# Logistic function from a tangent, and a new order of four engines' queues in a fused attention and expert kernel

**Profiler page.** One profiled execution on the slowest core, in us unless ns is written; L12 is line 12 of the kernel. 1 busy time (PEld: TensorE's weight loads), 2 busy tenths in 40 slices (PEclk: granted clock), 3 DMA queues, 4 the chain that ended last, 5 costly groups with the idle time before them and its releaser, 6 DMA issues.

```text
span 553.8 us, 12088 instructions
## 1 busy us (share of the span) xinstructions
PE 512.8 (93%) x4010; PEld 349.8 (63%) x4010; DVE 418.1 (75%) x1141; ACT 358.9 (65%) x1120; POOL 331.4 (60%) x480
## 2 busy tenths in 40 slices
PE   1999978988999698999999999999999999999997
PEld 1555535544565466677656677666776666777886
DVE  4488788999998787877878778788787888784031
ACT  2577677877767566877767777677776776874000
POOL 0112358988999535766556666555665555764195
PEclk9999999999999999999999999999999999999999
DMA  8997230023300403534334353333433434423772
GB/s 241 266 363 238 49 67 11 11 43 65 83 2 3 104 8 78 120 75 108 87 79 104 78 118 78 88 95 78 103 92 87 96 78 74 109 40 84 234 250 67
DMA packets 75963, 56.10 MB, mean 101 GB/s; under 512 B 28288, under 2 KB 74240, under 8 KB 75776
## 3 DMA queue, kind: packets, MB, share of 16 engines
q1 hardware_dynamic: 68752, 45.51, 29.7%
q0 software_dynamic: 6144, 9.44, 10.2%
q10 hardware_dynamic: 1008, 0.39, 0.3%
HBM read 38.82 MB, written 13.34 MB: 94 GB/s over the span
## 4 chain that ended last, share of the span: by engine, by line
PE 66%; DVE 19%; ACT 4%; POOL 4%; issue 3%; DMA 3%; SPq 0%; DVEq 0%; ACTq 0%
PE psum L1334 14%; PE psum L1345 10%; PE psum L1424 8%; PE psum L1313 5%; PE psum L1314 5%; PE psum L1315 5%; PE psum L1365 4%; PE psum L1273 4%; DVE small L1087 3%; DVE queries L1004 3%; POOL work L509 2%; PE psum L1204 2%; PE psum L1280 2%; PE psum L1375 2%; DVE work L996 2%
## 5 line engine op out<-in xcount | busy, mean ns | idle before, releaser
L509 POOL TENSOR_SCALAR work<-work,small 128x32 f32<-128x32 f32 (+15 forms) x224 | 111.0, 504 | 113.5 <-DVE small L1093 113.1
L760 ACT ACTIVATE work<-psum,small 128x512 f32<-128x512 f32 (+3 forms) x256 | 132.1, 526 | 12.6 <-DVE small L1087 11.6
L1087 DVE TENSOR_REDUCE small<-psum 128x2 f32<-128x832 f32 (+15 forms) x128 | 92.4, 722 | 35.9 <-PE psum L1317 33.6
L1334 PE MATMUL psum<-constants,work 128*128 128x128 f32 x640 | 96.3, 280 | 5.0 <-POOL work L509 3.7
L1334 PEld LDWEIGHTS psum<-constants,work 128*128 128x128 f32 x640 | 69.2, 141 | 33.3 <-issue 16.4
L1345 PE MATMUL psum<-work,values 128*64 128x256 f32 x640 | 80.8, 381 | 2.5 <-DVE work L1104 1.9
L1273 PE MATMUL psum<-work 128*128 128x512 f16 x320 | 79.0, 379 | 1.2 <-ACT queries L606 1.2
L768 ACT ACTIVATE work<-psum 128x512 f32<-128x512 f32 (+3 forms) x128 | 56.1, 438 | 35.2 <-PE psum L1334 34.9
L1104 DVE COPY work<-psum 128x512 f32<-128x512 f32 (+3 forms) x128 | 62.1, 485 | 17.3 <-PE psum L1334 15.1
L1313 PE MATMUL psum<-keys_t,queries 128*128 128x448 f16 (+15 forms) x256 | 69.9, 279 | 2.5 <-DVE queries L1004 1.4
L1314 PE MATMUL psum<-keys_t,queries 128*128 128x448 f16 (+15 forms) x256 | 69.9, 279 | 0.0
(11 more groups left out here) (141 smaller groups left out, 948.9 us busy)
## 6 DMA issues: line engine op xcount, KB each, us to landing
work<-in_L_ffn_w_gate_dram SPq DMA_DIRECT2D x32, 192.0 KB, 2.8
work<-in_L_ffn_w_up_dram SPq DMA_DIRECT2D x32, 192.0 KB, 3.6
work<-in_L_ffn_w_down_dram SPq DMA_DIRECT2D x32, 192.0 KB, 3.9
moe_sums<-queries SPq DMA_DIRECT2D x1, 4224.0 KB, 20.2
work<-moe_sums SPq DMA_DIRECT2D x8, 512.0 KB, 7.6
queries<-in_L_attn_h_dram SPq DMA_DIRECT2D x4, 512.0 KB, 12.1
queries<-in_L_attn_w_o_dram SPq DMA_DIRECT2D x2, 1024.0 KB, 17.2
token_rows<-work SPq DMA_DIRECT2D x1, 2048.0 KB, 8.1
```

The costliest lines, as they stand in the source:

```text
L509: pool.tensor_scalar(x, x, rinv[:, g % 4, s:s + 1], 1.0, ALU.mult, ALU.mult).then_inc(s_nrm[s], 1)
L760: ins = act.activation(PR[g % 4][:, s, 0:n], bank[:, 2 * (g % 2) + s, 0:n], ACT.Exp, bias=nmax[:, g % 4, s:s + 1], accum_out=sums[:, g % 4 ...
L1087: dve.tensor_reduce(nmax[:, g % 4, :], bank[:, x:x + 2, 0:keys(t)], AX.X, ALU.max, negate=True)\
L1334: ins = pe.transpose(bank[:, 4 + s, k * P:(k + 1) * P], PR[g % 4][:, s, k * P:(k + 1) * P], ident)
```

**Starting point.**

| | before |
|---|---|
| median of 3 runs | 555.17 us (553.41 to 556.66) |
| the profiled execution | 555.63 us |
| its span | 553.8 us |
| TensorE busy | 512.8 us, 93% |
| VectorE busy | 418.1 us, 75% |
| ScalarE busy | 358.9 us, 65% |
| GpSimd busy | 331.4 us, 60% |
| granted TensorE clock | 1.00 in all stretches |
| chain of waits | TensorE 66%, VectorE 19%, ScalarE 4%, GpSimd 4% |

**Computes.**

```python
attn = jnp.einsum('bhqd,bhkd->bhqk', q_full, k_full) * scale
attn = jnp.where(causal[None, None], attn, -jnp.inf)
attn_weights = jax.nn.softmax(attn, axis=-1)
out = jnp.einsum('bhqk,bhkd->bhqd', attn_weights, v)
...
gate = jnp.einsum('ech,ehf->ecf', xb, w_gate)
up = jnp.einsum('ech,ehf->ecf', xb, w_up)
hmid = jax.nn.silu(gate) * up
yb = jnp.einsum('ecf,efh->ech', hmid, w_down).reshape(E * CAP, h)
...
x = x + attention(xn) + experts(xn)
```

**Change tried.** The expert's logistic function is taken as (tanh(x/2)+1)/2: one tanh on ScalarE and two fused steps on VectorE, where four were. TensorE's queue has the scores of two units in a row, ahead of the transposes of unit g+1. ScalarE copies the attention product of the round before ahead of its first transposed half. VectorE takes the reciprocals, and GpSimd the scalings, of units g+4 and g+5 earlier in their queues; GpSimd's add of the expert rows comes after one scaling more.

```diff
--- before.py
+++ after.py
@@ -221,7 +221,7 @@
         XB = [xb0[:, :], lot(R_W)]
         Y = [lot(H) for _ in range(2)]
         XBT = lot(H).rearrange("p (c n) -> p c n", c=NC)
-        EG, D1, RG, GR, HM = (lot(F) for _ in range(5))
+        EG, GR, HM = (lot(F) for _ in range(3))
         HMT = lot(P)
         assert at[0] <= rows_at
         at[0] = rows_at
@@ -545,18 +545,20 @@
             pool.wait_ge(s_qt, 4 * NB)
             fetch(1, 1)
             pool.wait_ge(s_moe0, 16)
+            norm(1)
 
             for p in range(PAIRS):
                 g = 4 * p
-                norm(g + 1)
                 norm(g + 2)
                 if 0 < p < PAIRS - 1:
                     fetch((p + 1) % 4, p + 1)
                 norm(g + 3)
+                if p + 1 < PAIRS:
+                    norm(g + 4)
                 if p > 0:
                     add_rows((p - 1) % 4, p - 1)
                 if p + 1 < PAIRS:
-                    norm(g + 4)
+                    norm(g + 5)
             add_rows((PAIRS - 1) % 4, PAIRS - 1)
 
 
@@ -780,7 +782,7 @@
                     act.activation(XBT.rearrange("p c n -> p (c n)"), bank[:, 7, 0:H], ACT.Copy).then_inc(s_xbt, 1)
                 if f == 1:
                     act.wait_ge(s_f, g + 1)
-                    act.activation(EG, bank[:, 7, 0:F], ACT.Exp, scale=-1.0).then_inc(s_eg, 1)
+                    act.activation(EG, bank[:, 7, 0:F], ACT.Tanh, scale=0.5).then_inc(s_eg, 1)
                 if f == 2:
                     act.wait_ge(s_f, g + 1)
                     act.activation(HMT[0:F, :], bank[0:F, 7, 0:P], ACT.Copy).then_inc(s_hmt, 1)
@@ -797,10 +799,10 @@
             for p in range(PAIRS):
                 g, more = 4 * p, p + 1 < PAIRS
                 exps(g + 2)
+                if p > 0:
+                    o_high(2 * p - 1)
                 pt_out(g)
                 experts(g)
-                if p > 0:
-                    o_high(2 * p - 1)
                 pt_out(g + 1)
                 exps(g + 3)
                 experts(g + 1)
@@ -1115,13 +1117,11 @@
                 if f == 1:
 
                     dve.wait_ge(s_eg, p + 1)
-                    dve.tensor_scalar(D1, EG, 1.0, None, ALU.add).then_inc(s_hd, 1)
-                    dve.wait_ge(s_hd, p * 3 + 1)
-                    dve.reciprocal(RG, D1).then_inc(s_hd, 1)
-                    dve.wait_ge(s_hd, p * 3 + 2)
-                    dve.tensor_tensor(GR, bank[:, 7, 0:F], RG, ALU.mult).then_inc(s_hd, 1)
-                    dve.wait_ge(s_hd, p * 3 + 3)
-                    dve.tensor_tensor(HM, bank[:, 7, F:2 * F], GR, ALU.mult).then_inc(s_hm, 1)
+                    dve.scalar_tensor_tensor(out=GR, in0=EG, scalar=1.0, in1=bank[:, 7, 0:F], op0=ALU.add, op1=ALU.mult)\
+                        .then_inc(s_hd, 1)
+                    dve.wait_ge(s_hd, p + 1)
+                    dve.scalar_tensor_tensor(out=HM, in0=GR, scalar=0.5, in1=bank[:, 7, F:2 * F], op0=ALU.mult,
+                                             op1=ALU.mult).then_inc(s_hm, 1)
                 if f == 3:
                     dve.wait_ge(s_f, g + 1)
                     after(dve, s_add, p * 16 - 16)
@@ -1141,32 +1141,34 @@
             row_max(2)
             recip(1)
             pt_out(0)
+            recip(2)
 
             for p in range(PAIRS):
                 g, more = 4 * p, p + 1 < PAIRS
                 if 0 < p < PAIRS - 1:
                     indices((p + 1) % 4, p + 1)
-                recip(g + 2)
+                if p > 0:
+                    o_low(2 * p - 1)
                 row_max(g + 3)
                 pt_out(g + 1)
-                if p > 0:
-                    o_low(2 * p - 1)
                 if more:
                     row_max(g + 4)
                 recip(g + 3)
                 experts(g + 1)
                 pt_out(g + 2)
+                if more:
+                    recip(g + 4)
                 o_low(2 * p)
                 if more:
                     row_max(g + 5)
                 pt_out(g + 3)
                 if more:
-                    recip(g + 4)
                     row_max(g + 6)
                 experts(g + 3)
                 if more:
                     recip(g + 5)
                     pt_out(g + 4)
+                    recip(g + 6)
             o_low(UNITS // 2 - 1)
 
             def finish(j):
@@ -1395,9 +1397,9 @@
             for p in range(PAIRS):
                 g, more = 4 * p, p + 1 < PAIRS
                 scores(g + 3)
-                probs_t(g + 1)
                 if more:
                     scores(g + 4)
+                probs_t(g + 1)
                 experts(g + 1)
                 values(2 * p)
                 probs_t(g + 2)
```

**Predicted.** TensorE was taken to set the loop's pace, so only its waits could be won: 555.2 - 12 (round's end) - 1 (tangent) + 6 (cost of the new order) = 548 us, range 542 to 554.5 us.

**Outcome.** The kernel now needs 1.5% less time.

| | before | changed |
|---|---|---|
| median | 555.21 us (553.41 to 556.66) | 547.81 us (546.05 to 548.18) |
| ratio, 95% interval | | 0.9849 (0.9819 to 0.988) |
| span of the profiled execution | 553.8 us | 546.4 us |
| TensorE busy | 512.8 us, 93% | 513.7 us, 94% |
| VectorE busy | 418.1 us, 75% | 389.1 us, 71% |

What follows compares the result with a forecast made beforehand.

Steps and rivals of the forecast that it cites:

- the wait behind the late reciprocal: End of each round: unit g+4's late reciprocal and scaling hold its transposes 0.46 us past the last product; moving both ahead removes it.
- 12 us for that: Gain at the round's end from earlier reciprocals and scalings: 0.3 to 0.5 us over 31 rounds, estimated 12 us.
- the 0.3 us that it gave them: Gain at the end of shorter rounds: only about 0.3 us each.
- 1 us for the tangent: Logistic function: frees about 1 us of VectorE a round, but TensorE waited only 1.5 us in all; gain 1 us.
- no table reload: ScalarE's tangent in the logistic function: no table reload expected.
- 6 us as the price of the scores in a row: Value product close behind g+1's transposes, 0.2 us for four-block tiles; g+4's scores may wait 0.1 us; some 6 us back.
- The way to slower, through ScalarE's later queue: Later copy delays maxima and exponentials; TensorE waits mid-round, 0.6 us a round beyond the gain, near 562 us; slower chance 0.11.

**Why the prediction was right in sum, and wrong in three of its terms.**

The main cause of the 7.4 us: TensorE, which sets the pace, no longer waits at the end of rounds for the scaled probabilities of unit g+4. In the 23 later rounds that wait shrank by 5.1 us, and the transposes it held up by another 0.7; the first eight rounds, mostly through the tangent, give 2.2 us. With reciprocals and scalings alone put back to their old places in the changed kernel, the wait returned and the kernel took 554.21 us against 555.73 for the kernel before. But the move brings this only together with the two other parts: the tangent, and the scores of two units in a row, which fill the next wait. By the time of the loop, and of the loop without its first round, ahead of which the clock was low in some of these executions:

| | loop | without its first round |
|---|---|---|
| before | 309.9 us | 295.1 us |
| changed | 302.9 us | 288.0 us |
| reciprocals and scalings ahead alone | 309.6 us | 294.7 us |
| tangent alone | 307.9 us | 293.4 us |
| whole change without the earlier reciprocals and scalings | 308.9 us | 294.1 us |
| whole change without the tangent | 307.7 us | 293.4 us |
| whole change without the scores in a row | 307.3 us | 292.5 us |

**The prediction said that TensorE paces the loop, and that the wait behind the late reciprocal is what goes.** Right: TensorE's busy time stayed at 513 to 514 us while the span fell by 7.4, and the weight loads' waits for GpSimd fell from 14.5 us to 0.4.

**It counted 12 us for that, at 0.3 to 0.5 us in each of 31 rounds.** Mis-sized by half. The wait is 0.4 to 0.5 us only in the first three of a batch's eight rounds, which have the longest tiles (from product to transposes 1.11, 1.07 and 1.02 us became 0.59); in the fourth it was 0.17 us and 0.24 inside the transposes, in the eighth 0.15, and in the fifth to seventh none: 0.97 us before and after. Three of the five shorter rounds had nothing of the 0.3 us that it gave them, and the sum came out at twice the 5.8 us measured in the later rounds. The 14.5 us of weight loads' waits seemed to confirm it, but 21 of these 24 waits hold about 0.39 us in which the products ahead still streamed: the changed kernel shows that same 0.39 us, with "issue" as its cause, where nothing is late. At the end of the longest round the weight loads waited 0.91 us in the kernel before; less 0.39 that is 0.52, and 0.52 us were won there.

**It counted 1 us for the tangent.** Mis-sized. Alone it takes 2.0 us off the loop (1.6 without the first round), in the first batch's short rounds, where the expert transpose waited up to 0.89 us for VectorE's four steps. Within the new order it is worth 4.8 us (5.4 without the first round). TensorE's waits before showed only where the result itself was late (1.5 us), not the copies that the four steps hold up behind them once they come later. The scores in a row do make them later: in the later rounds ScalarE's expert step starts 1.28 to 1.39 us after the expert product with them, and 0.92 us after it in the kernel before and in the changed kernel with the scores apart, since the copy and the exponentials ahead of it in ScalarE's queue wait for the later transposes. In a round of the first batch, in the new order with the old function, the copy of unit g+2 started 1.50 us after the expert's first step, with the tangent 0.83 us. The reciprocal of 96 columns, 0.75 us, is the longest of the four steps; each of the two fused ones takes 0.25 us.

**It expected no table reload.** Right: the changed kernel has the same two table loads before the loop, and none at the tangent. The Trainium skill, page "ScalarE: Activation LUTs", section "Table sets: the hidden batching unit", lists tanh in the set of exp; the trace agrees. Of its table loads, the later one, by line:

```profile
L710 ACT ACT_TABLE_LOAD x1 | 1.3, 1283 | 0.0
```

Line 710 is the router's exponential, ahead of the loop.

**It counted 6 us as the price of the scores in a row.** Mis-sized, and the wrong sign in its main part. The price around the first product is 0.10 us where the tile has four blocks and 0.05 us behind it, 2.3 us in rounds 8 to 30; 1.3 us of that came back ahead of the expert product. (The prediction had ScalarE's copy start 0.2 us after the transposes; in the trace before it starts at 352.90, 0.04 us after their modelled end.) From 285 to 500 us no scores waited for exponentials. And the prediction held this part to be pure cost, so that the change without it should have been faster. It was slower: with only TensorE's scores apart again, the kernel took 552.93 us. The reason is the next shared buffer: the transposes of all units share one pair of PSUM banks. When the transposes of unit g+4 come 0.5 us earlier, those of unit g+1 come earlier too, and meet VectorE's copy, whose time is set by the exponentials of unit g+5 and has not moved: it starts 1.85 us after the second product before and with the reciprocals ahead alone. With the reciprocals ahead alone TensorE waited 0.50 us there, lost 4.9 us in rounds 8 to 30, and the kernel stayed at 555.68 us. The scores of unit g+4, about 1.2 us of work that waits for nothing there, fill that gap.

**The way to slower, through ScalarE's later queue, didn't come.** ScalarE's expert step did start 0.4 to 0.5 us later, but no scores waited for it. The prediction's 562 us for it is also some 1 us more than its own terms give: 555.2 - 13 + 31 x 0.6 = 560.8.

**The sum was right by luck.** 548 us against 547.81 came out because errors cancelled, in the loop's time: 12 us counted for about 6, 6 us of cost for about 1, and 1 us for the tangent for about 2.

**What to carry to other kernels.**

Moving one engine's work ahead in a loop of several in-order queues pays only as far as the next shared buffer: before counting a wait as won, follow the engine that stops waiting to its next semaphore, and see whether what releases that one has moved too. If not, put work that is already free there. A wait's size belongs to its kind of round: cut the loop by round and multiply by the number of that kind, and take the stream time ahead of a weight load off its idle time first. And an off-path engine's short steps can be worth more in the new order than in the old.

**What the runs showed of the hardware.**

VectorE's reciprocal costs by the column far more than a multiply: 128x2 took 158 ns and 128x96 took 753 ns, an estimate of 6.3 ns for each further column ((753 - 158) / 94), while a fused multiply of 128x96 took 0.25 us in all and a scaling of 128x480 took 0.47 us. The Trainium skill, page "VectorE: DVE Perf Modes", section "First, the fixed hardware budget", says that the reciprocal is an iterated divide; the trace agrees in that it is slow by the column.

The granted TensorE clock isn't the same in each execution of one kernel. The changed kernel's span was 544.2 us at a mean clock of 1.000 and 546.4 at 0.994. In the profiled execution the dip lies ahead of the loop: the clock was at 0.50 of full speed, the level of 1.2 GHz, from 42 to 48 us, after TensorE had been idle for about half of the two microseconds from 38 to 40. The last row has stretches of both levels:

```profile
36.00:38.00 2.00, 2.00 (x14) 0.98 (x12) 1.93 (x16) 1.29 (x4) 0.00 (x0) 1.00 1.09 383
38.00:40.00 2.00, 1.06 (x8) 0.72 (x7) 1.96 (x8) 1.97 (x8) 1.81 (x3) 1.00 1.09 384
40.00:44.00 4.00, 3.77 (x11) 1.78 (x11) 3.83 (x16) 1.02 (x5) 0.82 (x2) 0.66 0.92 326
```

The columns are the stretch, its length, the busy time of TensorE, its weight loads, VectorE, ScalarE and GpSimd, then the granted clock. The kernel before was idle for 1.0 of those 4 us in its profiled execution and kept 1.00, so what sets a dip off stays open.

In five of the six experiments' profiled executions another dip to 0.50 lies just ahead of the loop and in some reaches into it. With the reciprocals and scalings ahead alone it held from 187 to 193 us, the loop began at 191.71, and TensorE had been busy for 0.78 of the 3 us before; the kernel before was busy for 1.27 of the 4 us from 185 to 189 and kept 1.00. From 200 to 500 us the clock was 1.00 in every profiled execution. This is why the loop's time, best without its first round, tells parts of 1 or 2 us apart that whole executions don't.
